# Splitting 24 products of few columns into four products of 32 output rows each

### Which function is being tuned?

```python
# layer 0
qkv = (h @ Wqkv.T).reshape(b, n, 3, H, HD)
...
o = jnp.einsum('bhnm,bhmd->bhnd', attn, v)
x = x + o @ Wout.T
gate = jax.nn.softmax(tok @ Wgate.T, axis=-1)
...
# layers 1 and 2
emb = jax.nn.silu(t) @ ada_w + ada_b
shift, scale, gate_msa = jnp.split(emb, 3, axis=1)
norm = _layernorm(x) * (1.0 + scale[:, None]) + shift[:, None]
```

### What does the change do?

Each of the 24 products is written as four. A part takes 32 of the 128 weight columns, and writes the 32 output rows that belong to them; the moving operand is the same for all four. The numbers computed are the same, and no wait, signal or place in any engine's order changes. TensorE gets 72 more products.

```diff
@@ shift_scale
                 for j, name in enumerate(("shift", "scale")):
-                    last = M(ADA[:, GB * (2 * k + j):GB * (2 * k + j + 1)], mid(f"{name}{k}"), siluT[:, 0:GB], start=True, stop=True)
+                    for q in range(4):
+                        qs = slice(32 * q, 32 * (q + 1))
+                        last = M(ADA[qs, GB * (2 * k + j):GB * (2 * k + j + 1)], mid(f"{name}{k}")[:, qs], siluT[:, 0:GB], start=True, stop=True)
@@ fold_gate
                 for r in (2 * j, 2 * j + 1):
-                    last = M(own_bank(1, 1)[:, E * r:E * (r + 1)], wout_nat[:, P * r:P * (r + 1)], wgate, start=True, stop=True)
+                    for q in range(4):
+                        last = M(own_bank(1, 1)[32 * q:32 * (q + 1), E * r:E * (r + 1)], wout_nat[:, P * r + 32 * q:P * r + 32 * (q + 1)], wgate,
+                                 start=True, stop=True)
@@ fold_values
                 for r in (2 * j, 2 * j + 1):
-                    last = M(wu[:, r % 4, :, r // 4, :], wv_nat[:, r, :], wg_blk[:, r, :, :], start=True, stop=True)
+                    for q in range(4):
+                        qs = slice(32 * q, 32 * (q + 1))
+                        last = M(wu[qs, r % 4, :, r // 4, :], wv_nat[:, r, qs], wg_blk[:, r, :, :], start=True, stop=True)
```

### What does the profiler show before the change?

One profiled execution on the slowest core, in us unless ns is written; L12 is line 12 of the kernel. 1 busy time (PEld: TensorE's weight loads), 2 busy tenths in 40 slices (PEclk: granted clock), 3 DMA queues, 4 the chain that ended last, 5 costly groups with the idle time before them and its releaser, 6 DMA issues.

```text
span 140.5 us, 4935 instructions; the slowest of 8 cores (138.5 to 140.5 us)
## 1 busy us (share of the span) xinstructions
PE 132.5 (94%) x1958; PEld 97.5 (69%) x1958; DVE 110.8 (79%) x260; ACT 109.4 (78%) x250; POOL 33.6 (24%) x58
## 2 busy tenths in 40 slices
PE   6799999999999999999999998999999999899981
PEld 5497567866566746677487786899999565668751
DVE  0448999898989998999989989987997455423684
ACT  3227697897999899989989979998994787866270
POOL 8820030110240044084593321100001513000000
PEclk9999999999999999999999999999999999999998
DMA  4999996860800710807100000000000000000000
GB/s 109 212 304 306 363 326 201 304 241 0 297 6 0 237 67 5 297 6 245 63 7 0 5 5 0 5 5 0 5 2 2 5 0 0 0 0 0 5 0 23
DMA packets 4063, 12.84 MB, mean 91 GB/s; under 512 B 708, under 2 KB 1352, under 8 KB 3784
## 3 DMA queue, kind: packets, MB, share of 16 engines
q1 hardware_dynamic: 3896, 12.39, 27.0%
q10 hardware_dynamic: 144, 0.13, 0.4%
HBM read 12.45 MB, written 0.07 MB: 89 GB/s over the span
## 4 chain that ended last, share of the span: by engine, by line
PE 78%; ACT 9%; issue 4%; DVE 4%; DMA 3%; SPq 0%; ACTq 0%; DVEq 0%
PE PS_ALL L1364 17%; PE PS_ALL L1386 8%; PE PS_ALL L1396 6%; PE PS_ALL L1612 5%; PE PS_ALL L1596 5%; PE PS_ALL L1357 4%; PE PS_ALL L1370 4%; DMA fc<-in_wqk 3%; PE PS_ALL L1420 3%; ACT kT L554 3%; PE PS_ALL L1409 2%; ACT sq L526 2%; PE PS_ALL L1848 2%; PE PS_ALL L1437 2%; PE PS_ALL L1838 1%
## 5 line engine op out<-in xcount | busy, mean ns | idle before, releaser
L1364 PE MATMUL PS_ALL<-wqk,hT 128*128 128x512 f32 x64 | 32.6, 611 | 0.0
L526 ACT ACTIVATE sq<-PS_ALL 128x512 f32<-128x512 f32 x32 | 18.8, 594 | 6.2 <-PE PS_ALL L1364 5.6
L882 DVE TENSOR_REDUCE ss<-sq 128x8 f32<-128x512 f32 x32 | 21.2, 677 | 1.8 <-ACT sq L526 1.4
L890 DVE TENSOR_TENSOR qkn<-PS_ALL,rstd 128x512 f32<-128x512 f32 x32 | 21.5, 680 | 0.1
L1386 PEld LDWEIGHTS PS_ALL<-early,qkn 128*128 128x128 f32 x128 | 14.6, 142 | 6.6 <-issue 4.4
L1386 PE MATMUL PS_ALL<-early,qkn 128*128 128x128 f32 x128 | 18.3, 276 | 0.7 <-DVE qkn L890 0.5
L554 ACT ACTIVATE kT<-PS_ALL,early 64x512 f32<-64x512 f32 x24 | 17.9, 769 | 0.1
L363 POOL TENSOR_TENSOR smx<-smx,rden 128x512 f32<-128x512 f32 x6 | 7.1, 1190 | 33.6 <-DVE rden L928 33.6
L1364 PEld LDWEIGHTS PS_ALL<-wqk,hT 128*128 128x128 f32 x64 | 10.2, 192 | 5.3 <-issue 2.9
L546 ACT ACTIVATE qT<-PS_ALL,early 128x512 f32<-128x512 f32 x16 | 12.1, 774 | 1.0 <-PE PS_ALL L1386 1.0
L1357 PE MATMUL PS_ALL<-fc,early 128*128 128x256 f32 (+3 forms) x34 | 10.9, 422 | 0.0
(11 more groups left out here) (226 smaller groups left out, 261.9 us busy)
## 6 DMA issues: line engine op xcount, KB each, us to landing
fc<-in_fc SPq DMA_DIRECT2D x8, 512.0 KB, 4.7
mid_sb<-in_mid SPq DMA_DIRECT2D x1, 1666.0 KB, 17.2
rows_sb<-in_rows SPq DMA_DIRECT2D x1, 1286.0 KB, 21.2
fc<-in_wqk SPq DMA_DIRECT2D x4, 256.0 KB, 6.0
mid_sb<-in_ada SPq DMA_DIRECT2D x1, 512.0 KB, 8.3
wout_nat<-in_wout_nat SPq DMA_DIRECT2D x1, 512.0 KB, 9.2
wv_nat<-in_wv_nat SPq DMA_DIRECT2D x1, 512.0 KB, 10.3
wv<-in_wv SPq DMA_DIRECT2D x1, 512.0 KB, 11.6
```

What stands on the lines that cost most here:

```text
L526: AC(sq[:, c % 2, :], qk_bank(c), ACT.Square).then_inc(sq_done, 1)
L882: V.tensor_reduce(ss[:, 8 * c:8 * (c + 1)], sq[:, c % 2, :].rearrange("p (h d) -> p h d", d=HD), AX.X, ALU.add).then_inc(ss_done, 1)
L890: V.tensor_tensor(heads(qkn[:, cs]), heads(qk_bank(c)), over(rstd[:, 8 * c:8 * (c + 1)], 8, HD), ALU.mult).then_inc(qkn_done, 1)
L1364: M(qk_bank(c), hT[:, P * g:P * (g + 1)], wqk[:, CH * c:CH * (c + 1)], start=True, stop=True).then_inc(qk_mm, 1)
```

### How fast was the old version?

| | |
|---|---|
| time, median of 3 runs | 142.63 us (142.25 to 143.11) |
| the profiled execution | 142.25 us; span of its slowest core (core 3) 140.5 us |
| spans of the 8 cores | 138.5 to 140.5 us |
| granted TensorE clock | 0.995 to 1.000 of full speed on every core |
| busy: TensorE / VectorE / ScalarE / GpSimd | 94% / 79% / 78% / 24% |
| chain that ended last | TensorE 78%, ScalarE 9%, issue 4%, VectorE 4%, DMA 3% |

### Faster or slower?

Run time went up by 2.8%.

The kernel after takes 146.50 us, median of 4 runs (145.99 to 147.19), against 142.44 us (141.98 to 143.11): a ratio of 1.028, 95% interval 1.022 to 1.035. Forecast were 141.7 us and a range up to 142.9. Some executions, whatever the kernel, take longer with cores at a lower granted clock; the ratios and their intervals are of the others alone (in experiment 4 of three runs out of ten).

What follows compares the result with a forecast made beforehand. TensorE, busy 94% of the span, was taken to bound the kernel, with VectorE and ScalarE nearly full from 17 to 29 us. Gains of 0.25 + 0.2 + 0.4 = 0.85 us gave near 141.8, stated as 141.7 us, range 140.6 to 142.9.

Steps and rivals of the forecast that it cites:

- Price of a split product: On TensorE, four times two instructions, 137 ns, against 0.24 to 0.26 us whole; 0.11 us saved per product, 2.6 us in all.
- four score instructions stand in flight: Score products of 32 output rows over four row groups: 17 ns each, one alone 221 ns, so four overlap.
- What counts of the early ones: Of 18 early products, one pair on the chain gives 0.25 us, and pairs behind it perhaps 0.2 us.
- the pair in the chain: The only early pair on the chain, 0.54 us from 23.40 us; splitting it was to give 0.25 us.
- turn into waiting for VectorE's normalised heads: The rest of the early products' saving was to become waiting for VectorE, though a little more might survive.
- The late ones: Six products, 1.40 us from 107.05, before the tail's first transpose: shrink by 0.6 us, gain at most 0.44 us, limited by VectorE.
- The way to the other side: 32-row groups don't overlap beside full-width weight loads; TensorE loses some 0.05 us per product, about 143.5 us; slower at 0.11.

Runs made afterwards that it cites:

- experiment 4: The kernel after with the eight output-weight fold products whole again, the other 16 split: 142.03, 142.10 and 142.25 us, ratio 0.9996; the other seven runs 144.3 to 156.5 us.

### Why was the prediction wrong?

- **Main cause.** TensorE ran out of its own program: it got to the end of a part before the next part had arrived. The split puts 12 more instructions per product into TensorE's stream and shortens the time each takes, so the end of the part at hand (450 instructions into the built program) is reached at 24.6 us instead of 30.6. The next block of 256 instructions is a DMA packet that runs at 25.7 us in the kernel before and at 26.5 in the one after, among input transfers that fill all DMA engines (share 1.00). TensorE stopped for 4.17 us on the slowest core, at the same instruction on all eight. Three runs show that this is about the place in the program and the transfers, not about the products: with the score products of one group done twice and none split, every core stopped at instruction 450 and the kernel took 155.3 us; with the transfers held back the stop there vanished on all cores and returned at instruction 1,218, under the held transfers; with these transfers sent in three portions, even the kernel with whole products stopped, at instruction 1,474, and took 146.2 us. In all 46 such stops of over 1 us, over all cores and kernels, TensorE went on 1.1 to 1.6 us after the end of the packet that brings the block due at that place.
- **What the pages say of it.** The Trainium skill, "Runtime: NRT & Kernel Launch", section "Instruction fetch mechanics", says that each engine fetches its own program by DMA in blocks of 16 KiB, 256 instructions. The traces agree: packets of 0.016 MB, 17 of them for 4,366 instructions, and stops at 450, 706, 1,218 and 1,474. The same section calls the cost of crossing a boundary mostly hidden; here it was 2.5 to 4.9 us when the DMA engines were full, and nothing in the kernel before, where no core has a gap of over 0.05 us at any of these places. It also gives TensorE room for 2,048 instructions; with that many there ahead of time, no stop could stand at 450, and the measurement decides.
- **The clock.** Behind the stop the granted clock was 0.53 for 5 us, the lower level. Against the kernel before (its trace shifted by 0.21 us, so that both agree up to 23 us), TensorE was 0.4 us ahead at 23.2 us, 3.8 us behind right after the stop and 4.9 us behind at 34 us: the low clock cost another 1.1 us, during which one query and key product took 1.92 us where 1.12 is the rule. From 38 us to the late products it stayed 5.0 us behind, and behind them, which give 0.4 us back, 4.6. The spans differ by 4.4 (144.9 against 140.5, which leave that shift out), the medians by 4.1. The prediction had no term for the clock. The Trainium skill, "TensorE: Matmul & The Clock Gate", section "What's actually happening", has the array's clock gated by recent activity and either halved or full; the rows show both levels and the fall after an idle stretch.
- **Price of a split product: right.** Forecast was 0.14 us instead of 0.24 to 0.26; measured were 0.16, 0.14 and 0.11 us for the three kinds (3.3 us for all 24, against 5.9). The remark that four score instructions stand in flight doesn't follow from its rows, as 221 ns at one every 17 ns is 13; the price didn't rest on it.
- **What counts of the early ones: the size near, the step behind it wrong.** Of the 18 early products 0.45 us was to be gained (0.25 on the pair in the chain, 0.2 behind it). TensorE was 0.4 us ahead before it stopped, and with the later transfers held back, which took this stop away, six of the eight cores were 0.36 us ahead from 28 us to their next stop. The failing step is the next one, that the rest of the early saving would merely "turn into waiting for VectorE's normalised heads", which puts the price of being early and of the longer program at nothing. Being ahead was not free: it ran TensorE into the end of its program, a stop of 4.17 us and a lower clock behind it.
- **The late ones: right.** Six late products were to gain 0.44 us at most, bounded by VectorE. Split alone they gave 141.75 us against 142.25 (ratio 0.9959, 0.9913 to 1.0004), with the stretch at 0.58 us instead of 1.40, the transpose waiting 0.19 us for VectorE, and all eight cores 0.37 to 0.41 us ahead behind it. With the 0.36 us of the early ones that makes some 0.75 us, an estimate of what the 24 splits give where nothing stops TensorE; forecast were 0.85.
- **The way to the other side: right in sign, wrong in cause.** The prediction's one way to a slower kernel, at a chance of 0.11, was narrow tiles that don't overlap, 143.5 us. They overlapped; the number of instructions was the cost, and no sentence of the prediction counted them.
- **Open.** The moment at which a block is asked for isn't in the trace; that its packet queues behind the inputs is inferred from when it runs and from what moved with the transfers (with them held back the first packet started at 20.2 to 22.4 us, not 23.7 to 26.5). What fills the 1.1 to 1.6 us between the packet's end and TensorE's next instruction isn't shown either. Why the clock recovered after 5 us here, but only after more than 15.5 us of unbroken work where the scores were done twice, wasn't settled.

### What carries over to other kernels?

Splitting an instruction into cheaper ones has a second price, the length of the stream: find where the blocks of an engine's program begin (here 450 and every 256 from there), when the engine gets there, and what the DMA engines do in the microseconds before. An idle stretch put down to "issue", in the middle of a row of equal instructions, at the same one on every core, is the sign of it. Where the inputs are still coming in, keep the stream of the busiest engine short and save the split for a stretch with idle DMA engines.

### What did the runs show of the hardware that was not expected?

- The packet of 256 instructions ran 0.9 to 1.7 us before the 46 stops, mostly near 1.0, and TensorE went on 1.1 to 1.6 us after its end.
- Work that is ahead of time can cost more than it saves: 4.2 us of idle time for 0.4 us of lead, and with the scores of one group done twice 1.1 us of extra work came to 13 us (155.3 against 142.3), most of it a stop of 5.4 us and about 7 us lost at half clock behind it.
- When transfers start can decide more than what they carry: delaying 3.7 MB of inputs cost the kernel with whole products 2.7%, and its one core that hardly stopped spans 139.1 us, within the 138.5 to 140.5 of the cores before.
- Back to back, 32-row products of 4 columns took 12 ns per record (0.58 us for 48), less than the 17 ns of the score products with 64 columns.
